# Overlapping input patches loaded from DRAM in four transfers, and a second exponential moved up in the queue

## The edit

The host writes the 32 patches out in full (128 x 3,840 values, 1.97 MB) as `x_windows`, and four transfers of eight blocks each load them straight into `xw`: chunks 0 and 2 are issued on SyncE's queue between `pack_qk` and `pack_l0`, chunks 1 and 3 on ScalarE's queue behind `pack_mid`. `x_padded`, its tile and the eight copies are gone. `patches(u)` waits for its chunk. Apart from this, ScalarE runs the exponential of the second half of the sampled scores ahead of its two block copies of the first half.

```diff
-        xp = sb("xp", [128, HP, WP])
...
-        XW_ON_POOL, XW_ON_ACT, XW_ON_DVE = (1, 5, 6, 7), (3,), (0, 2, 4)
...
         def wait_windows(eng, bi):
-            for on, ready in ((XW_ON_POOL, xw_pool), (XW_ON_ACT, xw_act), (XW_ON_DVE, xw_dve)):
-                if count(on, bi):
-                    eng.wait_ge(ready, count(on, bi))
+            eng.wait_ge(windows_loaded[bi * CHUNKS // NI], 16)
...
-        def xw_copy_aps(bi):
...
+        def windows_aps(c):
+            at = slice(BLOCKS // CHUNKS * c, BLOCKS // CHUNKS * (c + 1))
+            return (xw[:, at, :, :].rearrange("p n r w -> p (n r w)"),
+                    windows_d[:, BLOCKS // CHUNKS * WIN * c:BLOCKS // CHUNKS * WIN * (c + 1)])
...
             sync.dma_start(packs["qk"][0:C, :], qk_d).then_inc(qk_loaded, 16)
-            sync.dma_start(xp[:, :, :], xp_d).then_inc(xp_loaded, 16)
+            for c in (0, 2):
+                sync.dma_start(*windows_aps(c)).then_inc(windows_loaded[c], 16)
             sync.dma_start(packs["l0"][:, :], l0_d).then_inc(l0_loaded, 16)
...
-            pool.wait_ge(xp_loaded, 16)
-            for bi in XW_ON_POOL:
-                pool.tensor_copy(*xw_copy_aps(bi)).then_inc(xw_pool, 1)
...
             act.dma_start(packs["mid"][:, :], mid_d).then_inc(mid_loaded, 16)
+            for c in (1, 3):
+                act.dma_start(*windows_aps(c)).then_inc(windows_loaded[c], 16)
...
-            act.wait_ge(xp_loaded, 16)
-            for bi in XW_ON_ACT:
-                act.activation(*xw_copy_aps(bi), ACT.Copy).then_inc(xw_act, 1)
             g_copy(1)
...
             exponentials_of_half(0)
+            exponentials_of_half(1)
             act.wait_ge(pr_zeroed, 1)
             blocks_of_half(0)
-            exponentials_of_half(1)
             w_copy(0)
             blocks_of_half(1)
...
-            dve.wait_ge(xp_loaded, 16)
-            xw_copy(0)
             dve.wait_ge(mid_loaded, 16)
...
             offsets(1)
-            xw_copy(2)
...
             g_copy(0)
-            xw_copy(4)
             g_copy(2)
```

More of the change, by code:

```diff
@@ L60 @@
 TOP = max(1, P // 2) - 1
+CHUNKS = 4
 SCALE = float(HD) ** -0.5
@@ L83, with program @@
 }
-def program(nc, x_d, xp_d, turned_d, qk_d, mid_d, l0_d, l1_d, ffn_d, out_d):
+def program(nc, x_d, windows_d, turned_d, qk_d, mid_d, l0_d, l1_d, ffn_d, out_d):
     ctx = ExitStack()
@@ L182, in program @@
         fin = sb("fin", [128, B, 2, C])
-        x_loaded, xp_loaded, qk_loaded, mid_loaded = sem("x_loaded"), sem("xp_loaded"), sem("qk_loaded"), sem("mid_loaded")
+        x_loaded, qk_loaded, mid_loaded = sem("x_loaded"), sem("qk_loaded"), sem("mid_loaded")
+        windows_loaded = [sem(f"windows_loaded{c}") for c in range(CHUNKS)]
         l0_loaded, l1_loaded, ffn_loaded, out_stored = sem("l0_loaded"), sem("l1_loaded"), sem("ffn_loaded"), sem("out_stored")
@@ L191, in program @@
         qk_done, qk_act, qk_dve = sem("qk_done"), sem("qk_act"), sem("qk_dve")
-        xw_pool, xw_act, xw_dve = sem("xw_pool"), sem("xw_act"), sem("xw_dve")
         xsum_ready, dir_done = sem("xsum_ready"), sem("dir_done")
@@ L864, in _ @@
             dve.tensor_reduce(xsum[:, :], x[:, :], AX.X, ALU.add).then_inc(xsum_ready, 1)
-            def xw_copy(bi):
-                dve.tensor_copy(*xw_copy_aps(bi)).then_inc(xw_dve, 1)
             def qk_copy(h):
@@ L1175 @@
         "x_dram": block_order(a["x"]).reshape(128, P),
-        "x_padded": np.pad(a["x"], ((0, 0), (0, 0), (REACH, REACH), (REACH, REACH)), mode="edge").reshape(128, HP, WP),
+        "x_windows": windows.reshape(128, BLOCKS * WIN),
         "x_turned": np.ascontiguousarray(windows.transpose(2, 1, 0)).reshape(WIN, BLOCKS * 128),
```

## What the kernel has to compute

```python
# layer 0, x is (2, 64, 16, 16), 4 heads of 16 channels
dirs = (x.mean((2, 3)) @ dir_W.T + dir_b).reshape(B, 4, 4, 2)       # 4 strips per head
dirs = dirs / max(norm(dirs), 1e-6)
Q, K, V = Wq x, Wk x, Wv x                                          # 1x1 convolutions
off = dirs[..., None, :] * linspace(-0.5, 0.5, 8)                   # 32 sampled points per pixel
g = clip(base + off, -1, 1)
sK, sV = bilinear(K at g), bilinear(V at g)
attn = softmax(q . sK * SCALE)                                      # over the 32 points
o = sum(attn * sV)
x = Wo @ groupnorm(o) + bo + x
# layer 1, tokens t = 256 per image, 64 channels
t = t + attention(layernorm(t), Wq, bq, Wk, bk, Wv, bv)             # 4 heads
u = layernorm(t); w = u @ wr + br
t = t + u + (top-127 tokens by w: w * (gelu(u @ w1 + b1) @ w2 + b2), others 0)
```

## Where the time went without the edit

| what | us |
|---|---|
| time, median of 3 runs (lowest to highest) | 64.53 (64.34 to 64.62) |
| the profiled execution's own time | 63.95 |
| its span on the core | 62.1 |
| PE busy | 52.3 (84%) |
| DVE busy | 36.1 (58%) |
| ACT busy | 26.8 (43%) |
| POOL busy | 9.4 (15%) |
| one 128 x 256 `tensor_scalar` of DVE (line 909) at 11.48 | 0.30 |
| `x_padded`, 288 KB, from issue to landing | 4.3 |
| `pack_mid`, 135.5 KB, from issue (1.17) to landing | 2.9 |

### Profiler output for the unedited kernel

How to read it: one execution, slowest core, us unless ns; L and a number is a source line. 1 busy time by engine, 2 the same in 40 slices (tenths; PEclk the granted TensorE clock), 3 DMA queues, 4 the chain that set the end, 5 groups by cost and what they waited for, 6 DMA issues and landing times.

```text
span 62.1 us, 1930 instructions
## 1 busy us (share of the span) xinstructions
PE 52.3 (84%) x811; PEld 37.1 (60%) x816; DVE 36.1 (58%) x106; ACT 26.8 (43%) x62; POOL 9.4 (15%) x26
## 2 busy tenths in 40 slices
PE   4999974699997868989998879799889999489930
PEld 1336815487884357889984445575557989155820
DVE  2907799664365978552125710728994208799770
ACT  2502774944415165645220325070036776279700
POOL 5999920000000000000000000000000000642000
PEclk9999999999999999999999999999999999999999
DMA  0892000254234164420630000000000000000002
GB/s 0 247 285 107 0 0 0 96 200 138 83 125 157 57 216 150 124 109 11 203 114 11 0 5 0 0 0 5 0 11 0 0 0 11 0 0 0 0 2 83
DMA packets 2320, 3.96 MB, mean 64 GB/s; under 512 B 264, under 2 KB 840, under 8 KB 2312
## 3 DMA queue, kind: packets, MB, share of 16 engines
q1 hardware_dynamic: 2024, 3.58, 17.5%
q10 hardware_dynamic: 288, 0.27, 1.5%
HBM read 3.72 MB, written 0.13 MB: 62 GB/s over the span
## 4 chain that ended last, share of the span: by engine, by line
PE 63%; DVE 15%; ACT 10%; issue 5%; POOL 2%; DVEq 0%; POOLq 0%; ACTq 0%
PE psum L392 8%; PE psum L428 8%; PE psum L529 6%; PE psum L614 4%; PE psum L591 4%; PE psum L444 3%; PE psum L625 3%; PE psum L500 3%; PE psum L649 2%; PE psum L541 2%; POOL xn2t L375 2%; PE psum L401 2%; PE psum L659 2%; ACT qk L720 2%; PE psum L604 2%
## 5 line engine op out<-in xcount | busy, mean ns | idle before, releaser
L392 PE MATMUL psum<-idle_bf 128*128 128x512 bf16 (+1 forms) x33 | 10.9, 432 | 1.5 <-POOL idle_bf L351 0.9
L375 POOL TENSOR_SCALAR xn2t<-t,tmv,trstd 128x64 f32<-128x64 f32 x2 | 1.1, 581 | 45.3 <-ACT trstd L828 45.3
L392 PEld LDWEIGHTS psum<-idle_bf 128*128 128x128 bf16 x38 | 3.7, 108 | 5.5 <-issue 2.7
L428 PE MATMUL psum<-qk,xw 128*64 128x64 f32 (+1 forms) x128 | 5.1, 225 | 1.8 <-ACT qk L720 1.2
L428 PEld LDWEIGHTS psum<-qk,xw 128*56 128x56 f32 (+1 forms) x128 | 4.3, 133 | 3.1 <-ACT qk L720 1.7
L1014 DVE TENSOR_REDUCE spread<-psum 128x2 f32<-128x512 f32 x8 | 4.9, 682 | 1.4 <-PE psum L591 1.4
L821 ACT ACTIVATE pe<-psum 128x512 f32<-128x512 f32 x8 | 4.1, 603 | 2.0 <-PE psum L614 2.0
L500 PE MATMUL psum<-prblk,taps_t 128*120 128x128 f32 x32 | 4.2, 279 | 0.5 <-DVE prblk L951 0.5
L500 PEld LDWEIGHTS psum<-prblk,taps_t 128*120 128x120 f32 x32 | 3.7, 183 | 1.2 <-DVE prblk L951 1.2
L625 PEld LDWEIGHTS psum<-v,pe 128*64 128x64 f32 x128 | 3.9, 138 | 0.5 <-issue 0.3
L529 PE MATMUL psum<-wf,xwt 120*64 120x32 f32 x128 | 3.9, 223 | 0.2 <-issue 0.2
(11 more groups left out here) (146 smaller groups left out, 96.0 us busy)
## 6 DMA issues: line engine op xcount, KB each, us to landing
xwt<-x_turned SPq DMA_DIRECT2D x8, 240.0 KB, 2.7
pack_ffn<-pack_ffn_dram SPq DMA_DIRECT2D x1, 481.5 KB, 3.2
pack_l<-pack_l_dram SPq DMA_DIRECT2D x1, 322.0 KB, 4.5
xp<-x_padded SPq DMA_DIRECT2D x1, 288.0 KB, 4.3
pack_l<-pack_l_dram SPq DMA_DIRECT2D x1, 257.0 KB, 2.5
pack_mid<-pack_mid_dram ACTq DMA_DIRECT2D x1, 135.5 KB, 2.9
x<-x_dram ACTq DMA_DIRECT2D x1, 128.0 KB, 2.3
out_dram<-fin SPq DMA_DIRECT2D x2, 64.0 KB, 1.6
```

The costliest lines, as they stand in the source:

```text
L392: mm(free[:, 0:width], idle_bf[:, :].to_broadcast([128, 128]), idle_bf[:, :].to_broadcast([128, width]), start=True, stop=True)
L428: last = mm(bank[G_BANK[u]][part, PLACES * BH * m:PLACES * BH * (m + 1)], window(n)[:, part], qk[:, PLACES * n:PLACES * n + PLACES, :, :], ...
```

## Forecast, written ahead of the run

Up to about 17 us TensorE was taken to bound the kernel, its patch products waiting for xw. The terms -0.45 - 0.57 + 0.2 gave -0.8 us, so 63.7 us was predicted, range 63.1 to 64.4.

## Timing with the edit

Change in run time: -2.8%.

The changed kernel took 62.09 us (median of 4 runs, 61.99 to 62.65) against 64.44 us for the kernel before (4 runs, 63.7 to 64.62). The ratio is 0.9717, with a 95% interval of 0.9657 to 0.9778, so 1.4 to 2.2 us were gained (the medians themselves lie 2.35 us apart). The profiled execution took 62.12 us with a span of 60.3 us, against 63.95 and 62.1 us. (In one experiment, that with the copies made early, the profiled execution of 63.62 us was a slow one, and the ratio given there goes by the three others.)

A forecast was written before the change was run, and what follows sets the result against it.

The forecast's parts named there:

- The waits between groups: Patch products: TensorE idled 0.10 us before the third group and 0.47 before the fourth; loaded patches save both, 0.57 us.
- VectorE held up by GpSimd: Ahead of the patch products: without GpSimd's copies two small VectorE operations take some 0.25 us each, products start 0.45 us earlier.
- The exponential's move: Second exponential ahead of ScalarE's block copies: first window weights held up 0.44 us, second transpose about 0.2 us later.
- The loads: Start transfers, 2.66 MB at 323 GB/s, end near 10.3 us; chunk 0 in by 6 us, others well ahead of their groups.
- the case in which the small transfers are delayed: Large transfers share queue bandwidth, pack_qk, x and pack_mid land over 1.5 us later: some 65.3 us; chance of slower 0.07.

## Looking back

### Why the prediction was wrong in size

**The main cause.** The gain is above all that TensorE's patch products no longer wait between groups. From the first product to the transposes behind the fifth group (each group is the products of four patches) they took 3.74 us before and 2.51 after, so 1.23 us of the 1.80 by which the profiled span shrank. The other terms are 0.60 us for VectorE freed from GpSimd's copies, 0.15 us by which the work ahead of them started earlier (see below), and 0.18 us lost by running the second exponential ahead of ScalarE's block copies: 1.23 + 0.60 + 0.15 - 0.18 = 1.80. The forecast was 63.7 us (63.1 to 64.4), 0.8 us of gain; measured were 62.09 us, and 1.4 to 2.2 us of gain.

**The waits between groups: right mechanism, half the size.** This is the step that failed: the prediction named the waits of the third and fourth group and put them down at their idle time, 0.10 and 0.47 us, so 0.57 in all, where the runs showed 1.23. Two things were missing. The fifth group waited as well, 0.07 us, for a VectorE copy that ended at 13.03 us. And each wait costs more than the idle time before it: the same 16 products' worth of work took 0.66 us alone behind a wait, but two such groups in a row took 1.12, so a group costs 0.46 us and a fresh start 0.20. Three starts saved are 0.60 us that no idle column shows, and 0.57 + 0.07 + 0.60 = 1.24, against 1.23 measured. With three late copies and their waits put back into the changed kernel, the five groups took 3.69 us again, of which only 0.52 was idle; with the kernel before changed only so that these copies came early, they took 2.52. Both rows, 1.12 for two groups and 0.66 for one, stood in the chain of the kernel before and could have been subtracted. In "TensorE: Matmul & The Clock Gate" (Step-by-step: what each phase is for) the Trainium skill says that in a stream the drain of one product overlaps the fill of the next, and that a single one cannot hide it; by that rule each broken stream pays it once more. The trace agrees so far that each start cost 0.20 us for these fp32 products; how much of that is the drain it does not show.

**VectorE held up by GpSimd: right mechanism, too small.** The prediction read two slow VectorE operations as held up by GpSimd's copies beside them. Both work on 128x32, and they were to fall from 0.46 and 0.49 us to some 0.25 each; they fell to 0.19 and 0.18, and one before them from 0.26 to 0.22. The patch products started 0.75 us earlier, 0.60 of it from this, against 0.45 forecast. With GpSimd's four copies put back into the changed kernel, into a tile that nobody reads, the operations took 0.45 and 0.49 us and the products started 0.53 us later. The Trainium skill states in "SBUF — State Buffer" (Who interferes with whom) that VectorE and GpSimd share a port pair as an exclusive lock, taken by VectorE instructions with two SBUF inputs against a GpSimd read, and by tensor_scalar in its two-port mode, and that one with at most one SBUF input outside those modes does not contend. The trace agrees: the addition (two SBUF inputs) and the maximum (a tensor_scalar on SBUF) were slow, while the operation before them that reads PSUM and one SBUF tile took 0.23 us beside GpSimd's copies and 0.22 without.

**The exponential's move: a small loss, as forecast.** The second exponential, moved ahead of ScalarE's two block copies, was to delay these and with them the window weights, 0.44 us for the first of them and 0.2 us in the end. The first were delayed by 0.57 us. Undoing the move in the changed kernel gave 0.17 us, making it alone in the kernel before cost 0.18, both read from the chain; the times could not resolve it (62.01 against 62.09 us, and a ratio between 0.9852 and 1.0026).

**The loads: harmless, as forecast, but for other numbers.** The first of the four large transfers was expected by 6 us and landed near 8.35, since they overlapped on their two queues instead of running one after the other. The rate of 323 GB/s taken for them was passed between 7 and 9 us (415 and 408 GB/s) and missed later (203 from 9 to 10), so that the fourth was in by about 10.9 us and the transfer behind them near 11.5, where 10.3 was forecast. The margin was 1.0 us for the first group of patch products and 0.5 us for the fifth. `pack_mid`, a small transfer that TensorE needs early, landed 2.6 us after its issue (2.9 before), so the case in which the small transfers are delayed and the time rises to 65.3 us did not come about.

**What stays open.** In the changed kernel the first product of x with `wqk` (the one that gives qk) started at 5.47 us in place of 5.70, and the VectorE work behind it 0.15 us earlier, which is the 0.15 us above. Just ahead of it in TensorE's queue stand three `keep_busy` products, listed here by shortest, median and longest time in ns, for the kernel before and the changed one:

```profile
L392 PE MATMUL psum<-idle_bf x3: 381/474/611, 4.8 to 5.5; 128*128 128x512 bf16 x3
```

```profile
L386 PE MATMUL psum<-idle_bf x3: 378/381/390, 4.7 to 5.2; 128*128 128x512 bf16 x3
```

In the profiles of eight kernels the product with `wqk` started between 5.35 and 5.99 us: at 5.35 to 5.47 in the three where all of these took under 400 ns, and at 5.66 or later in the five where the longest took 606 to 634. That is in no relation to GpSimd's copies (5.44 with them put back, 5.66 with the other three copies put back instead), and the granted clock was 1.0 in all; why the three products take longer in some executions is open. The medians, 64.44 and 62.09 us, lie further apart than the two profiled executions (63.95 and 62.12), so the typical execution of the kernel before loses about 0.5 us that its profile does not show; where is not known. Pauses of TensorE that cost 0.5 to 0.8 us showed in the profiles of three other kernels (last section), but the one of the kernel before has none.

### What to carry to other kernels

A wait in the middle of a stream of small products costs its idle time and the start of the stream: compare pieces of the chain of different length (two groups in one piece against one group alone) to get the second part before summing. Copies on an engine that is off the critical chain can still lengthen it, so small VectorE operations that take several times what their size suggests should be held against GpSimd's work at the same moment. Before replacing copies by transfers, see whether the late copies can be made early: in this kernel that alone brought a ratio of 0.974, next to 0.972 for the whole change.

### What was not expected of the hardware

- A wait that was already satisfied cost the stream nothing: each patch group still waits for its chunk, which was in before the group's turn came, and five groups ran as one piece of 2.52 us.
- Two transfers of 480 KB issued on one queue 0.6 us apart, beside two on the other, took 7.0 and 8.7 us from issue to landing: they overlapped rather than queue up. By 8.31 us that queue had moved 1.00 MB, while the first of the two and what stood ahead of it come to 0.59 MB.
- Long streams of TensorE paused with no releaser. In the two kernels with late copies and their waits put back, the sampled scores stood for 0.56 and 0.29 us after the 49th of 64 products and took 1.45 and 1.17 us in place of 0.69, so each pause also cost a start of 0.20. In the kernel before with the three copies made early, where no group of patches had to wait for its copy, the stream of 128 products that read `wf` and `xwt` stood for 0.28 us near its 118th product and took 4.42 us in place of 3.93. Extra waits are therefore not needed for such a pause. A packet of instructions was moved at 15.6 and 15.9 us in the first two, at 12.1 us in the changed kernel and at 14.4 in the kernel before; whether that has to do with the pauses was not tried.
